# Transformer layer on 8 cores: the last chunk of the second feed-forward split into two halves of 256 tokens

## What was changed

The stream now goes through a list of sub-chunks (chunk, first column, end column). In the second feed-forward the last chunk stands there twice, with columns 0 to 255 and 256 to 511, so it takes 64 steps of 256 columns instead of 32 of 512. `qm`, its slots and the output tiles are counted by sub-chunk. The output tiles of the first half are put at steps 4 to 11 of the second half; those of the second half follow the stream, in six PSUM banks. Each store now moves 256 columns. The first feed-forward has the list of four whole chunks.

```diff
@@ ffn_v1 @@
-        c, fc = divmod(g, NF)
+        v, fc = divmod(g, NF)
+        c, lo, hi = F["sub"][v]
...
-        PE.run(lambda e: e.matmul(ps[:, b, :], F["v1"][:, fc // 4, 0, 128 * (fc % 4):128 * (fc % 4 + 1)],
-                                  F["pb"][:, c % 2, 0, :], start=True, stop=False))
+        PE.run(lambda e: e.matmul(ps[:, b, lo:hi], F["v1"][:, fc // 4, 0, 128 * (fc % 4):128 * (fc % 4 + 1)],
+                                  F["pb"][:, c % 2, 0, lo:hi], start=True, stop=False))
...
-            F["hb"][:, g % 4, :], ps[:, b, :], AF.Gelu_apprx_tanh, bias=cols[:, C_B1 + fc:C_B1 + fc + 1]))
+            F["hb"][:, g % 4, lo:hi], ps[:, b, lo:hi], AF.Gelu_apprx_tanh, bias=cols[:, C_B1 + fc:C_B1 + fc + 1]))
@@ ffn_u2 @@
...
-            DVE.need(t, F["qm_free"][c % 2])
-            t0 = DVE.do(lambda e: e.tensor_scalar(F["qm"][:, c % 2, 0, :], ps[:, 3, :], 0.5, None, OP.mult))
-            ACT.need(t, F["qm_free"][c % 2])
-            t1 = ACT.do(lambda e: e.activation(F["qm"][:, c % 2, 1, :], ps[:, 4, :], AF.Copy, scale=0.5))
+            DVE.need(t, F["qm_free"][v % 2])
+            t0 = DVE.do(lambda e: e.tensor_scalar(F["qm"][:, v % 2, 0, lo:hi], ps[:, 3, lo:hi], 0.5, None, OP.mult))
+            ACT.need(t, F["qm_free"][v % 2])
+            t1 = ACT.do(lambda e: e.activation(F["qm"][:, v % 2, 1, lo:hi], ps[:, 4, lo:hi], AF.Copy, scale=0.5))
@@ ffn_v2 @@
...
-            x[:, c, m, :], ps[:, b, :], F["b2"][:, m:m + 1], x[:, c, m, :], OP.add, OP.add))
+            x[:, c, m, lo:hi], ps[:, b, lo:hi], F["b2"][:, m:m + 1], x[:, c, m, lo:hi], OP.add, OP.add))
@@ new_ffn @@
-                 rstd0_free=None, t_xin={})
+                 rstd0_free=None, t_xin={}, sub=[(c, 0, TC) for c in range(NCH)])
@@ out_tile @@
-        t = ffn_v2(F2, c, m, b)
+        t = ffn_v2(F2, v, m, b)
+        c, lo, hi = F2["sub"][v]
         SP.need(t)
-        ld_out.load(SP, d_out[c, :, m, :], x[:, c, m, :])
+        ld_out.load(SP, d_out[c, :, m, lo:hi], x[:, c, m, lo:hi])
@@ the end of build_nc @@
-    stream(F2, NCH)
+
+    F2["sub"][NCH - 1:] = [(NCH - 1, 0, TC // 2), (NCH - 1, TC // 2, TC)]
     for m in range(NM):
-        out_tile(3, m, (5, 6, 7)[m % 3])
+        put(NCH, 4 + m, out_tile, NCH - 1, m, (7, 5, 6)[m % 3])
+    stream(F2)
+    for m in range(NM):
+        out_tile(NCH, m, (5, 6, 7, 0, 1, 2)[m % 6])
     SP.need((ld_out.sem, ld_out.n))
```

More of the change, by code:

```diff
@@ L253, in ffn_v1 @@
         bank_free[b] = None
-        PE.run(lambda e: e.matmul(ps[:, b, :], F["v1"][:, fc // 4, 0, 128 * (fc % 4):128 * (fc % 4 + 1)],
-                                  F["pb"][:, c % 2, 0, :], start=True, stop=False))
-        t = PE.do(lambda e: e.matmul(ps[:, b, :], F["v1"][:, fc // 4, 1, 128 * (fc % 4):128 * (fc % 4 + 1)],
-                                     F["pb"][:, c % 2, 1, :], start=False, stop=True))
-        if fc == NF - 1:
+        PE.run(lambda e: e.matmul(ps[:, b, lo:hi], F["v1"][:, fc // 4, 0, 128 * (fc % 4):128 * (fc % 4 + 1)],
+                                  F["pb"][:, c % 2, 0, lo:hi], start=True, stop=False))
+        t = PE.do(lambda e: e.matmul(ps[:, b, lo:hi], F["v1"][:, fc // 4, 1, 128 * (fc % 4):128 * (fc % 4 + 1)],
+                                     F["pb"][:, c % 2, 1, lo:hi], start=False, stop=True))
+        if fc == NF - 1 and hi == TC:
             F["pb_free"][c % 2] = t
@@ L270, in ffn_u2 @@
                 PE.need(bank_free[3 + m])
-            f = lambda e, m=m: e.matmul(ps[:, 3 + m, :], F["u2"][:, fc, 128 * m:128 * (m + 1)],
-                                        F["hb"][:, g % 4, :], start=(fc == 0), stop=(fc == NF - 1))
+            f = lambda e, m=m: e.matmul(ps[:, 3 + m, lo:hi], F["u2"][:, fc, 128 * m:128 * (m + 1)],
+                                        F["hb"][:, g % 4, lo:hi], start=(fc == 0), stop=(fc == NF - 1))
             if m == 0:
@@ L278, in ffn_u2, with ffn_v2 @@
         if fc == NF - 1:
-            DVE.need(t, F["qm_free"][c % 2])
-            t0 = DVE.do(lambda e: e.tensor_scalar(F["qm"][:, c % 2, 0, :], ps[:, 3, :], 0.5, None, OP.mult))
-            ACT.need(t, F["qm_free"][c % 2])
-            t1 = ACT.do(lambda e: e.activation(F["qm"][:, c % 2, 1, :], ps[:, 4, :], AF.Copy, scale=0.5))
+            DVE.need(t, F["qm_free"][v % 2])
+            t0 = DVE.do(lambda e: e.tensor_scalar(F["qm"][:, v % 2, 0, lo:hi], ps[:, 3, lo:hi], 0.5, None, OP.mult))
+            ACT.need(t, F["qm_free"][v % 2])
+            t1 = ACT.do(lambda e: e.activation(F["qm"][:, v % 2, 1, lo:hi], ps[:, 4, lo:hi], AF.Copy, scale=0.5))
             bank_free[3], bank_free[4] = t0, t1
[L284 to L289, removed]
+            F["t_qm"][v] = [t0, t1]
+    def ffn_v2(F, v, m, b):
+        c, lo, hi = F["sub"][v]
+        PE.need(F["t_qm"][v], F["t_v2"], bank_free[b])
+        PE.run(lambda e: e.matmul(ps[:, b, lo:hi], F["v2"][:, 0, 128 * m:128 * (m + 1)], F["qm"][:, v % 2, 0, lo:hi],
                                   start=True, stop=False))
-        t = PE.do(lambda e: e.matmul(ps[:, b, :], F["v2"][:, 1, 128 * m:128 * (m + 1)], F["qm"][:, c % 2, 1, :],
+        t = PE.do(lambda e: e.matmul(ps[:, b, lo:hi], F["v2"][:, 1, 128 * m:128 * (m + 1)], F["qm"][:, v % 2, 1, lo:hi],
                                      start=False, stop=True))
         if m == NM - 1:
-            F["qm_free"][c % 2] = t
+            F["qm_free"][v % 2] = t
         DVE.need(t, F["t_b2"], F["t_xin"][c, m])
         t = DVE.do(lambda e: e.scalar_tensor_tensor(
-            x[:, c, m, :], ps[:, b, :], F["b2"][:, m:m + 1], x[:, c, m, :], OP.add, OP.add))
+            x[:, c, m, lo:hi], ps[:, b, lo:hi], F["b2"][:, m:m + 1], x[:, c, m, lo:hi], OP.add, OP.add))
         bank_free[b] = t
@@ L612, in build_nc, with stream @@
             put(c, 26 + (3 * m) // 4, ln2_scale, c - 1, m)
-    def stream(F, chunks, head=()):
-        n = chunks * NF
+    def stream(F):
+        n = len(F["sub"]) * NF
         for g in range(n + 2):
@@ L977, in build_nc @@
     vslot_free = [t_one, t_one]
-    stream(F1, NCH)
+    stream(F1)
     POOL.need(F1["t_u2"][127], F1["t_gelu"][127])
@@ L1523, in mean_in, with out_tile @@
             x[:, c, m, :], x[:, c, m, :], mu2[:, c % 2, :], OP.add))
-    def out_tile(c, m, b):
-        t = ffn_v2(F2, c, m, b)
+    def out_tile(v, m, b):
+        t = ffn_v2(F2, v, m, b)
+        c, lo, hi = F2["sub"][v]
         SP.need(t)
-        ld_out.load(SP, d_out[c, :, m, :], x[:, c, m, :])
+        ld_out.load(SP, d_out[c, :, m, lo:hi], x[:, c, m, lo:hi])
     def f2_stat(c, b1, b2):
```

## What the kernel has to compute

```python
def ffn(x, U1, V1, b1, U2, V2, b2):          # 1024 -> 256 -> 4096 -> 256 -> 1024
    P = x @ U1
    H = gelu(P @ V1 + b1)                    # tanh approximation
    return (H @ U2) @ V2 + b2

x = x + 0.5 * ffn(layernorm(x), ...)
x = x + attention(layernorm(x), ...)         # causal, 16 heads of 64
x = x + 0.5 * ffn(layernorm(x), ...)         # the same weights
```

## The kernel as it stood

| what | value |
|---|---|
| time, median of 3 runs | 857.52 us (857.49 to 857.94) |
| profiled execution: own time, span of its slowest core | 860.09 us, 858.6 us |
| busy over the span: PE, ACT, DVE | 96%, 75%, 54% |
| 780 to 820 us: PE busy, matmuls | 39.70 of 40.00 us, 184 |
| 840 to 850 us: PE busy, matmuls | 8.61 of 10.00 us, 38 |
| 850 to 858.6 us: PE busy, DMA share, rate | 1.89 us, 0.63, 228 GB/s |

### One profiled run, no edit

The page is one execution under the profiler, slowest core; times in us unless marked ns, Lnnn a source line. Parts: engine busy times, 40 slices in busy tenths (PEclk is TensorE's granted clock), DMA queues, the critical chain, the costliest instruction groups (busy, mean ns, idle before and its releaser), DMA issues.

```text
span 858.6 us, 13114 instructions; the slowest of 8 cores (852.3 to 858.6 us)
## 1 busy us (share of the span) xinstructions
PE 823.6 (96%) x4152; PEld 400.1 (47%) x4152; DVE 461.8 (54%) x720; ACT 644.5 (75%) x810; POOL 151.8 (18%) x184
## 2 busy tenths in 40 slices
PE   7999999999899999999999999999989999999996
PEld 3444445444445455454554555544434444444442
DVE  4567675566565744746447465385463332644452
ACT  3766766768566898989989899989767767776763
POOL 0210400003231212312124122222211000123000
PEclk9999999999999999999999999999999999999998
DMA  8999101000040002110011100035300020111122
GB/s 255 317 326 307 49 2 50 0 2 1 1 136 26 1 2 61 62 39 1 1 53 58 50 1 1 14 112 185 110 1 1 1 50 1 74 37 74 38 99 98
DMA packets 17930, 57.84 MB, mean 67 GB/s; under 512 B 2116, under 2 KB 3524, under 8 KB 17352
## 3 DMA queue, kind: packets, MB, share of 16 engines
q1 hardware_dynamic: 17864, 57.00, 21.3%
HBM read 43.35 MB, written 13.64 MB: 66 GB/s over the span
## 4 chain that ended last, share of the span: by engine, by line
PE 86%; DVE 4%; ACT 4%; issue 3%; DMA 1%; DVEq 0%; POOL 0%; ACTq 0%; SPq 0%; POOLq 0%
PE ps L1071 14%; PE ps L271 13%; PE ps L708 12%; PE ps L1109 12%; PE ps L254 6%; PE ps L256 6%; PE ps L1271 6%; PE ps L857 6%; PE ps L195 4%; ACT pt L1084 2%; PE ps L289 1%; PE ps L765 1%; PE ps L291 1%; PE ps L227 1%; DVE small L769 1%
## 5 line engine op out<-in xcount | busy, mean ns | idle before, releaser
L1084 ACT ACTIVATE pt<-ps,small 128x1024 bf16<-128x1024 f32 x320 | 322.2, 1028 | 80.5 <-PE ps L1071 73.3
L261 ACT ACTIVATE hb<-ps,cols 128x512 bf16<-128x512 f32 x256 | 171.8, 688 | 76.8 <-PE ps L256 76.0
L1071 PE MATMUL ps<-QZ,KM 128*128 128x512 bf16 (+1 forms) x640 | 176.8, 358 | 3.0 <-ACT pt L1084 2.9
L1109 PE MATMUL ps<-pt,V 128*128 128x512 bf16 (+3 forms) x640 | 169.8, 347 | 0.9 <-POOL V L919 0.9
L1093 POOL TENSOR_TENSOR pt<-pt,cb 128x256 bf16<-128x256 bf16 x128 | 86.8, 689 | 381.3 <-ACT pt L1084 381.2
L708 PE MATMUL ps<-yb,wqk 128*128 128x512 bf16 x512 | 140.4, 382 | 4.2 <-DVE small L769 1.5
L1109 PEld LDWEIGHTS ps<-pt,V 128*128 128x128 bf16 x640 | 62.4, 98 | 66.8 <-issue 2.4
L1071 PEld LDWEIGHTS ps<-QZ,KM 128*128 128x128 bf16 x640 | 60.9, 98 | 62.9 <-issue 15.0
L271 PE MATMUL ps<-hb,u2b 128*128 128x512 bf16 x256 | 77.0, 386 | 1.9 <-ACT hb L261 1.6
L271 PE MATMUL ps<-hb,u2c 128*128 128x512 bf16 x256 | 75.8, 381 | 0.3
L857 PE MATMUL ps<-wvb,yb 128*128 128x256 bf16 x512 | 73.5, 272 | 2.2 <-DVE small L769 1.6
(11 more groups left out here) (138 smaller groups left out, 867.7 us busy)
## 6 DMA issues: line engine op xcount, KB each, us to landing
x<-x SPq DMA_DIRECT2D x16, 512.0 KB, 16.2
out<-x SPq DMA_DIRECT2D x32, 256.0 KB, 2.3
stg<-u SPq DMA_DIRECT2D x10, 512.0 KB, 10.2
stg<-v SPq DMA_DIRECT2D x10, 512.0 KB, 12.5
wos<-wo SPq DMA_DIRECT2D x8, 512.0 KB, 3.7
wst<-wq SPq DMA_DIRECT2D x7, 512.0 KB, 3.5
wst<-wk SPq DMA_DIRECT2D x7, 512.0 KB, 4.4
wst<-wv SPq DMA_DIRECT2D x6, 512.0 KB, 7.9
```

What stands on the lines that cost most here:

```text
L261: F["t_gelu"][g] = ACT.do(lambda e: e.activation(F["hb"][:, g % 4, :], ps[:, b, :], AF.Gelu_apprx_tanh, bias=cols[:, C_B1 + fc:C_B1 + fc + ...
L1071: f = lambda e, j=j, kt=kt: e.matmul(ps[:, 2 * sl + j, lo:TC], KM[s][:, 128 * kt:128 * (kt + 1)], QZ[s][:, h, TC * c + lo:TC * (c + 1)], s ...
L1084: t_e[i] = ACT.do(lambda e: e.activation(pt[:, i % 4, :, lo:TC], ps[:, 2 * sl:2 * sl + 2, lo:TC], AF.Exp, bias=bias, scale=0.125))
L1109: f = lambda e, kt=kt, lo=lo, j=j: e.matmul(ps[:, b, lo:TC], V[gr % 2][:, kt, pr, 64 * h:64 * h + 128], pt[:, i % 4, j, lo:TC], start=(kt ...
```

## Timing with the edit

Run time stayed within half a per cent, down by 0.2%.

| | before | after |
|---|---|---|
| time, median of 14 runs each | 857.57 us | 855.75 us |
| ratio after / before, 95% interval | | 0.998 (0.9972 to 0.9989) |
| profiled execution: span of the slowest core, median of the 8 cores | 858.6, 854.5 us | 853.9, 852.7 us |
| stream: from the eviction of `qm` of the chunk before to the last one, median core | 30.53 us | 34.30 us |
| tail: from the last eviction of `qm` to the end of the span, median core | 12.23 us | 7.41 us |

The account below looks back on a forecast made before the run. Matmuls set the pace before; halved, the last chunk becomes bound by ACT. The stretch costs 4.2 us more, the tail returns 3.2 us, net about 1 us slower: 858.7 us, range 856.3 to 861.3.

Parts of the forecast that it names:

- the tail gives 3.2 us back: After the last chunk's stream: evictions 1.9 us less, and qm's eviction, first result and last store about 1.3 us more.
- the landing of the last 256 KB store: End of the tail: 2.7 us to land for 256 KB, part of the about 1.3 us beyond the evictions.
- Stream 4.2 us longer: Last chunk of the second feed-forward: 31.1 us before, 34.9 us after, plus about 0.4 us for the added qm eviction.
- 48 plain half steps would wait for ACT: Last chunk: 48 steps at 0.475 us, one gelu of 256 columns each, while PE needs 0.43 us.
- The matmuls of the first half's output: Second half of the last chunk: eight steps that also hold the first half's V2 matmuls, at 0.65 us each.
- an added eviction on ACT: Last chunk's stream: one more eviction of qm on ACT, about 0.4 us.
- The evictions at 0.39 us each: Tail: eight evictions at an estimated 0.39 us each with 256 columns, instead of 0.66 us.
- the 1.9 us expected from the first to the last issue: Tail: stores issued at the evictions' pace, so 1.9 us less from the first to the last.
- The net, about 1 us slower: Whole kernel: 4.2 us more in the stretch, 3.2 us back in the tail.
- The strongest way to the other side: Last chunk: gelus every 0.43 us leave 2 us of cost, 1 MB drains 4.5 us faster; 855.0 us; faster by over 0.2%: 0.17.

## Afterwards

### Why the prediction was wrong

The prediction was 858.7 us, 1.2 us slower, in a range from 856.3; measured were 855.75 us against 857.57, 1.8 us faster, and below the range. It split the end of the kernel in two, and so do the measurements: the stream, from the eviction of `qm` (the sums that `ffn_u2` makes over a chunk) of the chunk before to the last such eviction, and the tail, from there to the end. Stages are given for the median core of one profiled execution.

**The main cause of the gain is not in what the change is about.** In the kernel before, a 16 KB load of TensorE instructions fell amid the last eight stores. It kept one of the 16 DMA engines for about 1 us, and that engine never caught up: its share of a 256 KB store is 16 KB, at 25 GB/s 0.65 us, and a store was issued every 0.66 us. So every core waited at the end for one engine, 1.2 to 2.4 us. The change gives TensorE a longer program, and the load came ahead of the stores or, on four cores, at the first of them; no engine was left alone at the end. With 96 TensorE instructions added far from there, and nothing else changed, the kernel before took 855.52 us (ratio 0.9976), and its tail fell from 12.23 to 10.03 us. With 256 added, which put the load back, it took 857.15 us (0.9997) with a tail of 12.12 us.

Why did a load of about 1 us cost 2.2 us? The packets carry no engine's number, but their sum shows that one engine stands idle before the load's packet starts. Windows of the kernel before, its slowest core, whose packet starts at 853.23 us (columns: window, its length, busy us and instructions of PE, PEld, DVE, ACT, POOL, then granted clock, DMA share, GB/s):

```profile
850.00:851.75 1.75, 1.55 (x7) 0.38 (x6) 1.75 (x4) 0.00 (x0) 0.00 (x0) 1.00 1.02 379
851.75:853.20 1.45, 0.34 (x2) 0.00 (x0) 1.45 (x3) 0.00 (x0) 0.00 (x0) 1.00 0.97 356
```

For the 1.45 us before the packet the rate is 23 GB/s lower, about one engine's 25. With the 1.0 us of the packet that is the 2.4 us for which one engine then works alone. The same dip, 0.3 to 1 us long, stands before the packet on most other cores, and what the engine waits for in it isn't shown. On three cores (2, 3 and 4) the load also held up a store: its issue took 1.1 to 1.4 us instead of 0.33 and ended 0.37 to 0.39 us after the load's packet, and nearly all engines stood idle for about 0.5 us.

**The step that failed: the tail gives 3.2 us back.** It gave 4.8 us (12.23 to 7.41). The terms that the step named come out near it: with the load out of the way in both kernels, by 96 TensorE instructions added to each, the change shortens the tail by 2.8 us (10.03 to 7.24). What the step lacked is the load, 2.2 us in the kernel before and 0.2 us in the changed one. The prediction took 2.7 us for the landing of the last 256 KB store, the median of the stretch; on the core it was read from, a store took up to 4.9 us. The stretch at 25 GB/s and the one packet of the instruction queue could both be seen in the trace of the kernel before.

**Stream 4.2 us longer: near in size by luck (3.8 us measured, 30.53 to 34.30), wrong in its mechanism.** The prediction held that 48 plain half steps would wait for ACT, at 0.475 us each. A gelu of 256 columns does take 0.475 us, but the next begins before it ends, every 0.438 us, which is PE's four matmuls of 0.109 us. The Trainium skill, ScalarE: Activation LUTs, What ACT_TABLE_LOAD costs, says that back-to-back activations overlap by about 93 ns; the trace agrees that they overlap, with at least 37 ns here, and since PE sets the pace it doesn't show how far they could. So the plain steps cost 64 x 0.438 against 32 x 0.864 us, 0.4 us in all, where the prediction had 2.1 us (48 x 0.475 against 24 x 0.864). The matmuls of the first half's output, which it had at about 1.7 us, are 1.74 us: with all output after the stream it took 32.56 us. Two terms that it didn't have fill the place of the missing one. PE's idle time in this stretch grew from 0.24 to 0.96 us, at the two boundaries where `ffn_u2` waits for the eviction of `qm` and at the end, where it waits for the last gelus. Windows of exactly this stretch on core 0, of the kernel before:

```profile
811.18:841.71 30.53, 30.29 (x139) 13.35 (x137) 11.36 (x17) 20.98 (x32) 0.00 (x0) 1.00 0.19 70
```

and of the changed kernel:

```profile
810.65:844.95 34.30, 33.34 (x284) 24.40 (x281) 15.69 (x26) 28.38 (x65) 0.00 (x0) 1.00 0.26 93
```

ACT is busy for 28.38 of 34.30 us, so it is not what bounds the chunk. The waits are longer than PE's idle time shows, since a matmul of 256 columns has a record of 0.27 us and the next can start after 0.109. From start to start, on core 0 of the changed kernel, the first `ffn_u2` matmul after each boundary comes 0.78 and 0.51 us after the matmul before it, and those of the last two steps 0.33 us; in all the waits are about 1.5 us there and 0.5 us in the kernel before, 1.1 us more. And about 0.5 us is only where the stretch begins: six `ffn_v1` matmuls of the next steps run ahead of its first eviction, with 512 columns in the kernel before (1.3 us), and seven with 256 in the changed one (0.8 us). Together 0.4 + 1.7 + 1.1 + 0.5 = 3.7 of the 3.8 us. In place of the last two terms the prediction had 0.4 us, for an added eviction on ACT.

**The evictions at 0.39 us each: right** (one starts every 0.39 us). But the stores could not follow: they were issued every 0.48 us, so of the 1.9 us expected from the first to the last issue only 1.3 came (7 intervals of 0.66 against 7 of 0.48). The first issue came 0.8 us earlier after the eviction of `qm` (1.73 against 2.55 us).

**The net, about 1 us slower, holds for the change without the moved load**, as far as stages can tell: the changed kernel with 96 instructions added and the kernel before with the same 96 differ by +3.77 us of stream and -2.79 us of tail, 1.0 us slower. Their times (855.50 and 855.52 us, ratios 0.9983 and 0.9976) are too close for their intervals to confirm it, so this stays unproven. The strongest way to the other side that the prediction named was overlapping gelus and a faster drain of 1 MB; the first is what happened on ACT, but it didn't make the stream cheap, and with the load out of the way the whole tail gave 2.8 us, not the 4.5 named there.

### What to carry to other kernels

When a change at the end of a kernel adds or removes instructions, look in both traces at where the instruction loads fall and whether the DMA rate ends at once or in a long stretch of one engine's rate; a control that shifts the program by a few dozen harmless instructions, and one that shifts it by 256, tells that part from the change itself. Read the landing of the last store from the last stores, not from the median of them all. Splitting the last chunk pays only for what its early output takes out of the tail: here halving and early output cost 3.8 us of stream for 2.8 us of tail, once the load is out of the way.

### What the runs showed of the hardware

- One 16 KB instruction packet, which kept a DMA engine for 0.9 to 2.0 us, cost the end of this program 2.2 us: without it the stores of all 16 engines end together (within 0.2 us), and with it one engine goes on alone at 25 GB/s for 1.2 to 2.4 us (before), 1.5 to 3.0 us (with 256 instructions added). It doesn't catch up where stores come as fast as one engine can take its share (0.65 us of work every 0.66 us).
- The rate drops by about one engine's share for some time before that packet starts (379 to 356 GB/s for 1.45 us on core 7 of the kernel before).
- Such a load can hold up SyncE's issue of a store. Over all eight traces 135 stores of output were issued while a q8 load ran, or within 0.03 us before it; 71 took at most 0.45 us, as without one, and 64 took 0.46 to 1.93 us. Of these 64, 62 ended 0.3 to 0.45 us after the load's packet. Why some are held up and others aren't isn't shown.
- Adding 256 TensorE instructions left the load where it was against the tail, and adding 96 to the kernel before moved it from 3.2 to 4.9 us ahead of the last byte to over 11 us ahead of it.
- Behind evictions every 0.39 us SyncE issued stores of 128 KB one every 0.48 us, with 0.38 to 0.40 us for one issue in the records (0.33 us for the first); only the first two were 0.42 us apart.
- Gelus of 256 columns that take 475 ns each were started every 438 ns.
